# Index and first-level weights of a patch tokeniser loaded in equal pieces, one semaphore for each

## The edit

The index is loaded in eight pieces of 512 columns, each with a semaphore of its own, and the first level's weights in four pieces of four rows, each with a semaphore. The weights stand between the pieces of the index in the same queue. `one_hot` waits for its own piece in every chunk, and `embed0` for its piece of the weights in every second chunk. All other loads stay in their order behind these. The bytes are the same.

```
-            load_idx(0, 0, COLS0)
+            def load_idx(c):
+                cols = slice(c * COLS0, (c + 1) * COLS0)
+                sp.dma_start(idx_all[:, cols], t["idx0"][cols].partition_broadcast(P)).then_inc(s(f"ld_idx{c}"), 16)
+
+            def load_l0(quarter):
+                rows = slice(4 * quarter, 4 * quarter + 4)
+                sp.dma_start(w_l0[:, rows, :], t["w_l0"][:, rows, :]).then_inc(s(f"ld_l0_{quarter}"), 16)
+
+            load_idx(0)
             sp.dma_start(cst[:], t["cst"]).then_inc(s("ld_cst"), 16)
-            load_idx(1, COLS0, 2 * COLS0)
-            load_l0(0, 0, 4)
-            load_idx(2, 2 * COLS0, 4 * COLS0)
-            load_l0(1, 4, GP)
-            load_idx(3, 4 * COLS0, 8 * COLS0)
+            load_idx(1)
+            load_idx(2)
+            load_l0(0)
+            load_idx(3)
+            load_idx(4)
+            load_l0(1)
+            load_idx(5)
+            load_idx(6)
+            load_l0(2)
+            load_idx(7)
+            load_l0(3)
             sp.dma_start(ident[:], t["ident"]).then_inc(s("ld_ident"), 16)
...
             def embed0(c):
 
                 pe.wait_ge(s("v_picked"), c + 1)
-                if c in (0, 2):
+                if c % 2 == 0:
                     pe.wait_ge(s(f"ld_l0_{c // 2}"), 16)
...
             def one_hot(c):
 
                 cols = slice(c * COLS0, (c + 1) * COLS0)
-                if c in (0, 1, 2, 4):
-                    dve.wait_ge(s(f"ld_idx{(0, 1, 2, 0, 3)[c]}"), 16)
+                dve.wait_ge(s(f"ld_idx{c}"), 16)
```

More of the change, by code:

```diff
@@ L283, in _ @@
         def _(sp):
[L284 to L289, removed]
-            load_idx(0, 0, COLS0)
-            sp.dma_start(cst[:], t["cst"]).then_inc(s("ld_cst"), 16)
-            load_idx(1, COLS0, 2 * COLS0)
-            load_l0(0, 0, 4)
-            load_idx(2, 2 * COLS0, 4 * COLS0)
-            load_l0(1, 4, GP)
-            load_idx(3, 4 * COLS0, 8 * COLS0)
+            def load_idx(c):
[5 more added lines that the diff above has]
+            load_idx(0)
+            sp.dma_start(cst[:], t["cst"]).then_inc(s("ld_cst"), 16)
+            load_idx(1)
[9 more added lines that the diff above has]
+            load_l0(3)
             sp.dma_start(ident[:], t["ident"]).then_inc(s("ld_ident"), 16)
```

## The program it belongs to

```
def _level(x, idx, W, b, p, gp):
    Bsz, C, H, _ = x.shape
    h = H // p
    t = x.reshape(Bsz, C, h, p, h, p).transpose(0, 2, 4, 3, 5, 1).reshape(Bsz, h * h, p * p * C)
    t = t[:, idx]
    t = t.reshape(Bsz, h * h // gp, gp * p * p * C)
    return t @ W.T + b
...
h = tok_ref(x, W0..W2, b0..b2, Wf, bf, idx0, idx1, idx2)   # 3 levels, interpolated, joined, @ Wf.T + bf
h = concatenate([cls_tok, h], axis=1)
h = h + attn(layernorm(h))
h = h + ffn(layernorm(h))
```

## Where the time went without the edit

| what | value |
|---|---|
| time, median of 3 (lowest to highest) | 139.19 us (138.76 to 141.07) |
| the profiled execution: its time; its span | 139.43 us; 137.6 us |
| busy share of the span: PE, DVE, ACT, POOL | 86%, 64%, 43%, 32% |
| DMA by slice of 3.44 us, tenths busy (from the span's start) | 3 9 9 9 9 9 3 0 3 9 9 |
| what it moved, GB/s | 90 198 271 260 230 270 58 2 85 394 431 |
| granted TensorE clock in the same slices, tenths | 9 9 9 7 7 9 9 9 9 9 7 |

### Its profile

How to read it: one execution, slowest core, us unless ns; L and a number is a source line. 1 busy time by engine, 2 the same in 40 slices (tenths; PEclk the granted TensorE clock), 3 DMA queues, 4 the chain that set the end, 5 groups by cost and what they waited for, 6 DMA issues and landing times. The chain is left out here.

```text
span 137.6 us, 2607 instructions
## 1 busy us (share of the span) xinstructions
PE 118.2 (86%) x930; PEld 95.4 (69%) x930; DVE 87.8 (64%) x244; ACT 59.0 (43%) x119; POOL 43.8 (32%) x85
## 2 busy tenths in 40 slices
PE   5895969996799799768698899968899899999991
PEld 4443747775599688646556655638799799999960
DVE  1648299497936689884747118835976197655772
ACT  3346177752328296013636483535575622212100
POOL 8578720000000579411000200003787027960000
PEclk9997799999757999655558999999999999999999
DMA  3999993039900000000000000000000000010001
GB/s 90 198 271 260 230 270 58 2 85 394 431 40 2 0 5 0 0 0 0 0 5 0 5 0 0 3 5 0 0 0 5 0 2 0 5 57 0 0 2 58
DMA packets 5068, 8.54 MB, mean 62 GB/s; under 512 B 1664, under 2 KB 3328, under 8 KB 4928
## 3 DMA queue, kind: packets, MB, share of 16 engines
q1 hardware_dynamic: 4448, 8.09, 20.4%
q0 software_dynamic: 320, 0.20, 0.7%
q10 hardware_dynamic: 288, 0.10, 0.3%
HBM read 7.99 MB, written 0.39 MB: 61 GB/s over the span
## 5 line engine op out<-in xcount | busy, mean ns | idle before, releaser
L653 PE MATMUL bank<-xt,wf_hi 128*128 128x258 f32 x108 | 24.1, 299 | 1.1 <-DVE arena L1421 1.1
L1323 DVE TENSOR_REDUCE maxraw<-bank 128x2 f32<-128x512 f32 x24 | 15.8, 685 | 6.7 <-PE bank L830 6.7
L653 PE MATMUL bank<-xt,wf_lo 128*128 128x258 f32 x72 | 19.5, 283 | 0.0
L653 PEld LDWEIGHTS bank<-xt,wf_hi 128*128 128x128 f32 x108 | 18.0, 189 | 1.7 <-DVE arena L1421 1.7
L374 POOL TENSOR_TENSOR wf_lo<-arena,wf_hi 128x1156 fp32r<-128x1156 f32 x4 | 9.7, 2442 | 28.8 <-DVE cls_wide L1311 28.0
L576 ACT ACTIVATE arena<-bank 128x512 f32<-128x512 f32 x24 | 12.9, 595 | 12.0 <-PE bank L893 12.0
L1023 PE MATMUL bank<-arena 128*128 128x192 f32 x72 | 14.5, 330 | 0.0
L673 PE MATMUL bank<-onehot,pix_part 128*96 128x512 f32 x32 | 11.1, 467 | 3.6 <-DVE onehot L1164 3.4
L595 ACT ACTIVATE arena<-bank 128x258 f32<-128x258 f32 x18 | 6.7, 386 | 17.4 <-PE bank L653 17.2
L886 PE MATMUL bank<-qkt 32*128 32x256 f32 x96 | 11.9, 367 | 2.5 <-ACT arena L576 1.3
L653 PEld LDWEIGHTS bank<-xt,wf_lo 128*128 128x128 f32 x72 | 13.6, 189 | 0.0
(11 more groups left out here) (178 smaller groups left out, 237.7 us busy)
## 6 DMA issues: line engine op xcount, KB each, us to landing
arena<-in_w_ff SPq DMA_DIRECT2D x4, 578.0 KB, 5.4
arena<-in_idx SPq DMA_DIRECT2D x1, 1024.0 KB, 13.7
arena<-in_w_down SPq DMA_DIRECT2D x1, 864.0 KB, 8.6
arena<-in_w_l SPq DMA_DIRECT2D x1, 576.0 KB, 10.3
w_raw<-in_w_qkv SPq DMA_DIRECT2D x2, 288.0 KB, 10.4
arena<-in_idx SPq DMA_DIRECT2D x2, 256.0 KB, 3.5
arena<-in_idx SPq DMA_DIRECT2D x1, 512.0 KB, 8.1
arena<-in_w_l SPq DMA_DIRECT2D x2, 192.0 KB, 7.8
```

The lines of the kernel that those rows point to most:

```text
L653: ins = pe.matmul(dst, lhs, rhs, start=(n == 0), stop=(n == len(PASSES) - 1))
L1323: v.tensor_reduce(maxraw[:, b, :, h], src.rearrange("p (c n) -> p c n", c=CHUNKS), AX.X, ALU.max, negate=True).then_inc(s("v_max"), 1)
```

## Measured

Run time went up by 1.9%.

The kernel after takes 141.74 us (median of 4, 140.82 to 142.03) beside 138.97 us before: a ratio of 1.0194, 95% interval 1.0129 to 1.0259. The profiled execution took 141.54 us, its span is 139.7 us (137.6 before). The change moves the lines by 6 or 7, so L1153 is now L1159, L366 is L373, L459 is L466, L685 is L692.

What follows compares the result with a forecast made beforehand. The prediction took the kernel, where the change acts, to be bound by the index arriving. Its sum was 139.2 - 1.3 (shorter stage) + 0.3 (TensorE gap) = 138.2 us, 8 times in 10 between 136.4 and 139.9.

Steps and rivals of the forecast that it cites:

- The index no longer binds, and chunk 7 starts near 17.7 us: In the chunk loop: index pieces all landed by about 17.3 us, chunk 7 starting near 17.7 instead of 22.55, 4.8 less.
- Most of that is lost because ScalarE must wait for the ten gathers: At `got_rows` on ScalarE: ready at about 19.5 us, it waits for the gathers, so not all 4.8 us is kept.
- The gathers land at about 23, a gain of 1.3 us: At `got_rows`: last gather issued at 17.33, last two take 6.3 us to land; stage 1.3 us shorter, perhaps 2.
- A gap on TensorE from 20.5 to 23.6, at a cost of 0.3 us: TensorE idle from about 20.5 to 23.6 while the gathers are awaited; an estimated 0.3 us charged for this.
- The way to a slower kernel that it named: Gathers no sooner; halved clock for transposes, both `embed0` groups, mix, reaching the projections: about 141 us; over 2% slower: 0.08.

## Review

### Why the prediction was wrong

The main cause: the change turned a wait for the index into a wait for the gathers, and that wait left TensorE 4.42 us without work, after which its clock stood at 0.51 for 8.5 us. The tail of the embedding, from the copy of the gathered rows to the first matmul that adds the coarse levels, took 9.25 us instead of 5.70. With the same loads and the same wait, but 19 matmuls of zeros in the gap, the clock stayed at 1.00, the tail was 5.59 us and the time was that of the kernel before (139.58 us, median of ten, beside 140.00; ratio 1.0005, 0.9952 to 1.0059, where the change alone measured 141.74 us and 1.0194). With the loads of before and a gap of 3.75 us made by hand the tail was 9.23 us. The prediction charged this gap with 0.3 us.

Point by point:

- **The index no longer binds, and chunk 7 starts near 17.7 us: right.** It started at 17.29 us (22.55 before), 5.3 us earlier, and behind the chunk before it, not behind a load.
- **Most of that is lost because ScalarE must wait for the ten gathers: right.** It waited 4.70 us, and its copy of the gathered rows began only 0.46 us earlier than before. With the gathers replaced by two early plain loads in both kernels, the kernel with the change took 135.74 us and the one without it 141.33 (139.38 with the gathers): the change brings its gain once this wait is out of the way. (These two runs leave the reordering of the two coarse levels out.)
- **The gathers land at about 23, a gain of 1.3 us: mis-sized.** They released ScalarE at 23.83, a gain of 24.29 - 23.83 = 0.46 us. Most of the miss is in the addition: an issue at 17.33 and 6.3 us to land make 23.6, a gain of 0.7. The last issue was also taken at 17.33 "whatever the index does", and it came at 20.11: VectorE's index operations now follow each other with no wait, and the issue of a gather grew from 1.00 to 1.42 us (median); with those operations cut to 8 columns it was 0.94. For the landing this mattered less: with the last issue at 16.61 the gathers still released ScalarE at 23.19 only, 0.64 us earlier.
- **A gap on TensorE from 20.5 to 23.6, at a cost of 0.3 us: the step that failed.** That there would be a gap was forecast (it was 20.17 to 24.59), and that it would cost something. The price was not: the tail grew by 9.25 - 5.70 = 3.55 us. One chunk's multiplication by the weights (`embed0`) at 1.83 instead of 1.03 us, behind a gap of 1.8 us before the change, showed what a group of matmuls behind a gap can cost: 0.8 us. The transposes, the coarse matmuls, two such `embed0` groups (1.91 and 2.08 us) and the mix stand in one chain behind this gap; the prediction charged the whole chain with less than half of what one group had lost.
- **The way to a slower kernel that it named (the clock halved for the whole tail, and then in the projections, about 141 us): right for the tail, not for the projections.** Its prices for the tail, 0.8 us for each of two `embed0` groups and as much again for the rest, add up to 3.2 us; 3.55 were measured. The projections ran at 0.76 instead of 0.52. The expected range ended at 139.9 us, below this way.

The sum as measured in the two profiled executions, up to the first normalised tokens for the projections: -0.46 (gathers) + 3.55 (tail) - 1.01 = +2.08 us (37.08 instead of 35.00). The 1.01 us come back because the step from the first mix to these tokens took 5.01 us before and 4.00 after. VectorE's own work sets part of that step: before the change VectorE came to the layer norm of these tokens only at 32.02 us, 2.03 us after the mix had begun; with the change it had nothing left to do by then and stood idle 2.70 us, up to 33.48.

Of the 2.08 us, 0.91 come back by the first exponentials of the attention (63.11 before, 64.28 after), where the projections' clock is 0.76 instead of 0.52 from 36 to 43 us, and 0.19 more by the gate of the experts (93.54 before, 94.52 after). Between the gate and the second expert, 0.87 are lost again, where the clock is 0.72 instead of 1.00 from 93 to 99 us. This last loss is not shown to belong to the change: a low stretch at this place (0.54 to 0.76) is in six of the eight profiled executions, among them the two with plain loads, whose tails had no gap; only the kernel before and the one with the filled gap lack it. Nor is 1 us at the gate clear of what one execution can differ by: the kernel before with plain loads, its tail at 1.00, came to the gate at 94.42. So the traces show the 3.55 us of the tail. That the gap is also the main cause of the longer time rests on the timed executions with the gap filled, not on adding up these two traces, and the kernel with the change alone was not timed again beside them.

The Trainium skill, "TensorE: Matmul & The Clock Gate", section "HAM oscillation — how this bites in real kernels", describes a wait for a DMA between groups of matmuls that throttles the clock, so that the next group starts cold. This case's trace agrees: 4.42 us of waiting for gathers, then 0.51 over 8.5 us.

The Trainium skill, "SBUF — State Buffer", section "SBUF: two separate sides", says that during an operation of VectorE that takes both ports GpSimd is locked out of a pair of ports that the two share and cannot write the descriptors of a DMA. The issues of 1.42 us with full operations on VectorE and 0.94 us with short ones fit that, though no run shows that the lock is the reason; that the landing is delayed as much does not show here (3.5 us earlier in issue, 0.64 us in landing).

### What to carry to other kernels

When a wait is taken away, name the next thing that the same consumer waits for, and put its landing, not its issue, into the sum. If the new wait leaves TensorE without work, price the whole chain behind the gap at the low clock, from a row of the same trace where that happened: here the wait for the gathers left 0.46 of the 5.3 us that the chunks had gained, and the gap of 4.4 us that it made cost 3.55 us of tail. Keeping TensorE at work through the gap recovered the loss (139.58 us), but only removing the next wait got the gain (135.74 us with plain loads).

### What the runs showed of the hardware

- After the gap of 4.42 us TensorE's rows show it busy 8.49 of 8.50 us from 24.60 to 33.10, and the clock stood at a mean of 0.51: it had fallen within the gap, at 22 to 23 us, and was back at 1.00 only from 33 us on. With ten matmuls of zeros in the gap and 1.91 us left idle it fell too, about 1 us after work had begun again (0.60 over the same stretch).
- With 19 matmuls of zeros in the gap the clock stayed at 1.00.
- The gathers released ScalarE at 23.83, 23.92 and 23.19 us with the last issue at 20.11, 19.67 and 16.61. What sets this landing was not isolated.
